# Attention kernel: moved copies and scalings, a bank for each score chunk, the last tiles by query halves, and a new order

### Which function is being tuned?

```python
# layer 0, x: (B=4, C=128, HW=256)
norm = (x - mean(x)) / sqrt(var(x) + 1e-5)            # per batch and channel
F, G, H = f_w @ norm + f_b, g_w @ norm + g_b, h_w @ x + h_b
att = softmax(F.T @ G)                                 # (256, 256) per batch
x1 = o_w @ (H @ att.T) + o_b + x
# layer 1
q, k, v = [x1; emb] @ Wq, [x1; emb] @ Wk, x1 @ Wv      # emb: 64 position features
o = softmax(q_h @ k_h.T * 0.25) @ v_h                  # 8 heads of 16
out = (o @ Wout + bout) + x1
```

### Which lines change?

- The bias additions, PSUM copies, scalings and bf16 splits are spread anew over VectorE, ScalarE and GpSimd, and each has its own semaphore. GpSimd issues four stack blocks instead of eleven; the others are issued by the queues of SyncE and ScalarE.
- `SCORE` names a bank for each of the 32 score chunks where there were two banks in turn, and all other bank tables are new.
- No tile is `DIRECT` any more: all 16 take the two rows that `shift` brings. The last `shift` stands ahead of the first store.
- The last two transposed tiles of batch 3 are exponentiated, multiplied and turned by halves of 128 queries (`last_exp`, `half_attend`, `half_turn`).
- x comes in four loads instead of three; batch 1's statistics and both normalisations stand ahead of the value weights on VectorE.
- The order in every engine's program is new.

The diff, cut to its core (semaphores' renaming is left out):

```diff
-DIRECT = ((3, 2),)
-FG, FG_SECOND = (3, 1, 1, 6), 7
-ENERGY, ENERGY_SECOND = (5, 3, 5, 2), 3
-ATT_T, VAL = (6, 4, 0, 5), (6, 5)
-FIRST, VALUE = (0, 3, 7, 7), (6, 1, 1, 6)
-WEIGHT_BANK, EMB_BANK, QK_FIRST, QK = 7, 4, (7, 5), (2, 7, 7, 5)
-SCORE, SCORE_T = (3, 2), (4, 6)
-MAX_T = (4, 1, 1, 1, 1, 0, 5, 2)
-OUT, LAST_OUT = (0, 2, 4), (0, 3)
-AV = ((0, 0), (1, 1), (0, 0), (1, 3))
-POOL_STACKS = ((0, 0, 0), (0, 0, 1), (0, 1, 0), (0, 5, 0), (0, 3, 0), (0, 2, 0), (1, 3, 0), (1, 4, 0), (1, 2, 0), (3, 3, 0), (3, 4, 0))
+F_BANK, G_BANK = (1, 4, 4, 1), (2, 1, 5, 0)
+ENERGY, ENERGY_SECOND = (0, 6, 2, 6), 2
+ATT_T, ATT_T_SECOND, VAL = (7, 6, 3, 1), 3, (1, 2)
+FIRST, VALUE = (0, 5, 3, 1), (7, 4, 3, 6)
+WEIGHT_BANK, EMB_BANK, QK_FIRST, QK = 5, 7, (3, 1), (1, 5, 5, 2)
+SCORE = (7, 1, 2, 0, 0, 2, 4, 5, 0, 6, 1, 7, 6, 1, 3, 2, 3, 1, 2, 3, 1, 3, 2, 1, 2, 1, 2, 1, 0, 2, 1, 0)
+SCORE_T = (2, 4, 4, 6, 4, 6, 4, 6, 4, 6, 4, 6, 4, 0, 3, 6)
+MAX_T = (5, 7, 7, 5, 5, 0, 5, 1)
+OUT, LAST_OUT = (6, 0, 3), (1, 4)
+AV = ((0, 0), (3, 3), (2, 2), (5, 0))
+AV_LAST = (2, 1)
+POOL_STACKS = ((1, 5, 0), (2, 2, 0), (2, 4, 0), (3, 1, 0))
...
+            for b in range(B):
+                sp.dma_start(x_sb[:, b, :], x[b]).then_inc(x_in[b], 16)
...
+            stack_block(sp, 0, 3, 0)
+            stack_block(sp, 0, 1, 0)
+            stack_block(sp, 0, 0, 0)
+            stack_block(sp, 0, 5, 0)
             stack_block(sp, 0, 3, 1)
...
+            scale_tile(1, 1)
+            part1_of_first(pool, pool.tensor_copy, 0)
+            scale_tile(2, 1)
+            first_rest(pool, 1)
             last_part(pool, 1)
-            pool_stack(1, 4)
+            scale_tile(3, 1)
+            pool_stack(1, 5)
             max_parts(pool, 0)
...
+            def last_exp(t, i):
+
+                c = TILES + t
+                act.wait_ge(scoreT_done, (B - 1) * T_CHUNKS + c + 1)
+                act.wait_ge(av_done, (B - 3) * T_CHUNKS + c + 1)
+                act.activation(probs[:, (B - 1) % 2, 1, t, :, i * HALF:(i + 1) * HALF],
+                               bank(SCORE_T[(B - 1) * T_CHUNKS + c], 2).rearrange("p k (j s) -> p (k j) s", j=2)[:, :, i * HALF:(i + 1) * HALF],
+                               ACT.Exp, scale=SCALE).then_inc(last_probs, 1)
...
             f_bias(0)
-            g_bias(0)
-            tile_exp(0)
-            val_copy(0)
-            tile_exp(1)
-            embed_copy()
             f_bias(1)
             g_bias(1)
-            attT_copy(0)
+            tile_exp(0)
+            tile_exp(1)
+            attT_tile(act, act.copy, 0)
+            val_copy(act, act.copy, 0)
             first_exp(1)
-            f_bias(2)
-            keys_part0()
-            g_bias(2)
-            first_part(1)
-            first_part(0)
-            attT_copy(1)
-            f_bias(3)
+            attT_copy(act, act.copy, 1)
+            stack_block(act, 0, 4, 0)
+            first_exp(2)
+            scale_tile(2, 0)
+            stack_block(act, 0, 2, 0)
             g_bias(3)
-            first_exp(2)
-            first_scale(2)
+            stack_block(act, 0, 5, 1)
+            stack_block(act, 0, 1, 1)
+            part0(act, act.copy, 1)
+            val_copy(act, act.copy, 1)
+            attT_copy(act, act.copy, 2)
+            part1(act, act.copy, 1)
             first_exp(3)
-            val_copy(1)
-            attT_copy(2)
-            first_scale(3)
-            stack_block(act, 1, 5)
-            attT_copy(3)
-            part0(2)
-            maxT_copy(0)
-            v_copy(0)
-            v_copy(1)
-            part1(2)
+            scale_tile(3, 0)
+            v_copy(act, act.copy, 0)
+            attT_copy(act, act.copy, 3)
+            stack_block(act, 1, 2)
+            maxT_copy(act, act.copy, 0)
+            part1(act, act.copy, 2)
+            stack_block(act, 2, 3)
             stack_block(act, 2, 1)
-            stack_block(act, 2, 4)
-            v_copy(2)
-            v_copy(3)
-            part0(3)
-            maxT_copy(1)
+            v_copy(act, act.copy, 2)
+            part0(act, act.copy, 3)
+            v_copy(act, act.copy, 1)
+            maxT_copy(act, act.copy, 1)
             second_exp(0, 0)
...
             dve.memset(warm[:], 0.0).then_inc(warm_ready, 1)
             norm_stats(0)
+            norm_stats(1)
             normalise(0)
+            normalise(1)
             value_weights()
-            norm_stats(1)
+            g_bias(0)
             norm_stats(2)
-            normalise(1)
             tile_max(0)
             tile_max(1)
+            tile_reciprocal(0)
+            scale_tile(0, 0)
+            tile_reciprocal(1)
+            scale_tile(0, 1)
             normalise(2)
+            first_max(1)
+            attT_tile(dve, dve.tensor_copy, 1)
+            f_bias(2)
             norm_stats(3)
-            tile_norm(0)
-            tile_norm(1)
-            first_max(1)
+            first_reciprocal(1)
             residual(0)
+            g_bias(2)
+            scale_tile(1, 0)
+            part0_of_first(dve, dve.tensor_copy, 0)
+            rest_of_first(0)
             normalise(3)
-            first_norm(1)
-            queries_part0()
+            part0_of_first(dve, dve.tensor_copy, 1)
             rest_of_first(1)
-            rest_of_first(0)
+            part1_of_first(dve, dve.tensor_copy, 1)
+            first_max(2)
             last_of_first(dve, 0)
             last_of_first(dve, 1)
-            first_max(2)
+            first_reciprocal(2)
             residual(1)
-            first_reciprocal(2)
+            embed_copy(dve, dve.tensor_copy)
+            qk_add(1)
+            f_bias(3)
+            second_max(0)
...
+            last_turn()
+            last_reciprocal()
+            last_norm()
+            half_turn(0)
+            half_reciprocal(0)
+            half_turn(1)
+            half_reciprocal(1)
+            half_norm(0)
+            half_norm(1)
+            half_turn_back(0)
+            half_turn_back(1)
+            half_finish(0)
+            half_finish(1)
 
...
-                take(SCORE[n % len(SCORE)], score_max, n + 1)
+                take(SCORE[n], score_max, n + 1)
                 for i in range(2):
-                    last = pe.matmul(bank(SCORE[n % len(SCORE)])[:, i * S:(i + 1) * S],
+                    last = pe.matmul(bank(SCORE[n])[:, i * S:(i + 1) * S],
...
+            def half_attend(t, i):
+
+                b = B - 1
+                if t == 0:
+                    take(AV_LAST[i], o_T_last, i + 1)
+                pe.wait_ge(last_probs, TILES * i + t + 1)
+                for j in range(PER):
+                    last = pe.matmul(bank(AV_LAST[i])[j * ROWS:(j + 1) * ROWS, 0:HALF],
+                                     v_sb[:, b, t, PER + j, :, :].rearrange("p i d -> p (i d)"),
+                                     probs[:, b % 2, 1, t, j, i * HALF:(i + 1) * HALF], start=(t == 0), stop=(t == TILES - 1),
+                                     tile_position=(0, j * ROWS))
+                if t == TILES - 1:
+                    last.then_inc(av_last, 1)
...
             value_weights()
             f_and_g(0)
+            f_and_g(1)
+            energy(0)
+            energy(1)
             values(0)
-            energy(0)
-            f_and_g(1)
-            embed_once()
+            attention_T(0)
+            f_and_g(2)
+            first_out(0)
             embed_first()
-            attention_T(0)
-            energy(1)
-            first_out(0)
-            f_and_g(2)
-            project(0)
-            f_and_g(3)
+            project_first()
             attention_T(1)
             energy(2)
             first_out(1)
+            embed_once()
+            f_and_g(3)
+            project(1)
+            attention_T(2)
+            values(1)
+            scores(0)
             energy(3)
-            project(1)
-            values(1)
-            attention_T(2)
-            project_v(0)
-            scores(0)
             scores(1)
             first_out(2)
             scores(2)
+            scores(3)
+            project_v(0)
+            project(2)
             attention_T(3)
-            scores(3)
-            project(2)
-            project_v(1)
             scores(4)
+            scores(5)
+            scores(6)
             transposed_max(0)
-            scores(5)
             first_out(3)
-            scores(6)
+            scores(7)
             project_v(2)
-            scores(7)
             project(3)
             scores(8)
-            project_v(3)
             scores(9)
-            scores_T(0, 0)
+            project_v(1)
             transposed_max(1)
...
             attend(2, 2)
             scores_T(3, 0)
+            scores_T(3, 1)
+            second_out(0)
             attend(2, 3)
-            scores_T(3, 1)
+            attend(3, 0)
             scores_T(3, 2)
+            scores_T(3, 3)
+            attend(3, 1)
             second_out(1)
-            scores_T(3, 3)
-            attend(3, 0)
-            attend(3, 1)
```

(188 more changed lines are left out.)

270 lines of the change are left out of this document (126 added, 144 removed).

### Where does the old version spend its time?

The page is one execution under the profiler, slowest core; times in us unless marked ns, Lnnn a source line. Parts: engine busy times, 40 slices in busy tenths (PEclk is TensorE's granted clock), DMA queues, the critical chain, the costliest instruction groups (busy, mean ns, idle before and its releaser), DMA issues.

```text
span 61.6 us, 1218 instructions
## 1 busy us (share of the span) xinstructions
PE 56.0 (91%) x420; PEld 36.5 (59%) x420; DVE 43.9 (71%) x103; ACT 38.1 (62%) x75; POOL 22.4 (36%) x44
## 2 busy tenths in 40 slices
PE   3997999999999999999997999999999999999430
PEld 1336978688868986877762464555655543465120
DVE  0047798059786899999899798989795977404930
ACT  0900557927988974384399466889596868496300
POOL 6111433000399009885854772202402212403410
PEclk9999999999999999999999999999999999999999
DMA  0599600000026736574372666120000200000222
GB/s 0 182 366 225 206 3 0 0 0 0 0 83 149 194 81 148 147 197 128 73 206 74 166 146 192 34 70 3 0 3 0 84 12 5 0 0 0 84 84 86
DMA packets 6471, 5.28 MB, mean 86 GB/s; under 512 B 834, under 2 KB 6018, under 8 KB 6466
## 3 DMA queue, kind: packets, MB, share of 16 engines
q1 hardware_dynamic: 4834, 2.92, 17.2%
q10 hardware_dynamic: 1200, 1.25, 7.2%
q0 software_dynamic: 432, 1.05, 6.7%
HBM read 1.51 MB, written 0.52 MB: 33 GB/s over the span
## 4 chain that ended last, share of the span: by engine, by line
PE 77%; DVE 11%; DMA 4%; issue 1%; POOL 1%; DVEq 0%
PE psum L900 13%; PE psum L845 12%; PE psum L879 9%; DVE neg_max L580 7%; PE psum L787 6%; PE psum L765 6%; PE psum L823 5%; DMA x_sb<-x 4%; PE psum L831 3%; PE psum L753 3%; PE psum L779 3%; PE psum L745 3%; PE psum L757 3%; PE psum L919 2%; PE psum L803 2%; PE psum L856 2%
## 5 line engine op out<-in xcount | busy, mean ns | idle before, releaser
L580 DVE TENSOR_REDUCE neg_max<-psum 128x2 f32<-128x512 f32 x32 | 20.8, 682 | 2.1 <-PE psum L845 1.9
L407 ACT ACTIVATE probs<-psum 128x1024 f32<-128x1024 f32 x16 | 15.8, 1018 | 4.1 <-PE psum L879 3.1
L845 PE MATMUL psum<-stack 96*128 96x256 bf16 x64 | 12.0, 275 | 0.7 <-DVE neg_max L580 0.3
L879 PE MATMUL psum<-stack 98*128 98x256 bf16 (+1 forms) x64 | 10.2, 273 | 0.1
L193 POOL DMA_DIRECT2D stack<-qk_part x11 | 7.0, 677 | 9.1 <-ACT qk_part L385 6.0
L900 PE MATMUL psum<-probs,v_sb 128*32 128x256 f32 x128 | 9.2, 387 | 0.0
L845 PEld LDWEIGHTS psum<-stack 96*128 96x128 bf16 x64 | 5.0, 98 | 5.8 <-DVE neg_max L580 4.2
L879 PEld LDWEIGHTS psum<-stack 98*128 98x128 bf16 (+1 forms) x64 | 5.9, 97 | 2.8 <-issue 1.4
L288 POOL TENSOR_TENSOR out_sb<-out_raw,x 128x256 f32<-128x256 f32 x3 | 2.2, 726 | 7.5 <-ACT out_raw L400 7.5
L278 POOL TENSOR_TENSOR rstd<-var_eps,neg_half 128x1 f32<-128x1 f32 x4 | 2.3, 576 | 6.4 <-DVE var_eps L489 6.4
L911 PE MATMUL psum<-warm 128*128 128x512 bf16 x10 | 3.7, 543 | 0.9 <-DVE warm L639 0.9
(11 more groups left out here) (86 smaller groups left out, 92.1 us busy)
## 6 DMA issues: line engine op xcount, KB each, us to landing
stack<-qk_part SPq DMA_DIRECT2D x10, 128.0 KB, 2.5
stack<-qk_part POOLq DMA_DIRECT2D x5, 128.0 KB, 2.7
out<-out_sb SPq DMA_DIRECT2D x4, 128.0 KB, 1.7
ws<-w_second ACTq DMA_DIRECT2D x1, 384.0 KB, 5.8
stack<-qk_part POOLq DMA_DIRECT2D x6, 64.0 KB, 2.3
stack<-qk_part SPq DMA_DIRECT2D x6, 64.0 KB, 2.4
stack<-qk_part ACTq DMA_DIRECT2D x3, 128.0 KB, 2.5
x_sb<-x SPq DMA_DIRECT2D x2, 128.0 KB, 2.8
```

The lines of the kernel that those rows point to most:

```text
L407: act.activation(probs[:, b % 2, c // TILES, c % TILES, :, :].rearrange("p j s -> p (j s)"), bank(at, 2).rearrange("p k n -> p (k n)"), AC ...
L580: dve.tensor_reduce(neg_max2[:, b, t, h:h + 2], bank(SCORE[n % len(SCORE)]).rearrange("p (h s) -> p h s", h=2), axis=AX.X, op=ALU.max, neg ...
L845: last = pe.matmul(bank(SCORE[n % len(SCORE)])[:, i * S:(i + 1) * S], q_stack[0:STACK, b, h + i, t * P:(t + 1) * P], k_stack[0:STACK, b, h ...
L879: last = pe.matmul(to, k_stack[0:rows, b, head, t * P:(t + 1) * P], q_stack[0:rows, b, head, :], start=True, stop=not direct)
```

### What were the times without the change?

| | before |
|---|---|
| time, median of two runs | 64.64 us |
| profiled execution's own time | 63.82 us |
| span of its profile | 61.6 us |
| TensorE (PE) busy | 56.0 us, 91% |
| VectorE (DVE) busy | 43.9 us, 71% |
| ScalarE (ACT) busy | 38.1 us, 62% |
| GpSimd (POOL) busy | 22.4 us, 36% |
| granted TensorE clock | full in all slices |

### What did the forecast say?

TensorE was taken to bound the kernel almost from end to end, broken by VectorE's maxima in the score stage. Terms of 0.84 + 1.4 + 0.4 = 2.6 us off 64.64 gave 62.0 us, range 60.2 to 64.0 us.

### Did it help?

Faster: a run takes 3.8% less time than it did.

The changed kernel takes 62.58 us (median of 11 runs, 61.52 to 62.95) against 64.54 us for the kernel before in the same series (10 runs). The medians are 1.96 us apart; the ratio is 0.9619, with a 95% interval of 0.9555 to 0.9682. A ratio and its interval compare only the runs within 1.5% of each kernel's fastest, while a median is that of all runs, so the two differ a little. The profiled execution took 62.32 us.

The account below looks back on a forecast made before the run.

Parts of the forecast that it names:

- a removed tile of a dearer kind: Chunk (3, 2) on TensorE's path: its four shift matmuls of 0.21 us leave the chain, 0.84 us off.
- banks and an earlier start of the maxima: Score stage: more banks let TensorE work on while maxima queue, and maxima can begin earlier; 1.4 us off.
- the split of the last tiles: End of the kernel: the last turn, 0.45 us, and its successors are halved; 0.4 us off.
- The earlier start: Batch 0's projections start some 2 us sooner, as the embedding product (1.06 us) and others move behind them; within the 1.4 us.
- The way to the slower side: Slower GpSimd scalings and copies delay batch 0's and 1's splits; maxima 2.5 us late, end 65.2 us; slower by over 2%: 0.08.

### Why was the prediction right in its time and wrong in part of its sum?

The kernel was forecast at 62.0 us, in a range of 60.2 to 64.0 us, and faster by over 2%; it took 62.58 us against 64.54 us, a ratio of 0.9619 (0.9555 to 0.9682). The sum was 0.84 us for a removed tile of a dearer kind, 1.4 us for banks and an earlier start of the maxima, and 0.4 us for the split of the last tiles. The first term was too small, the second was not there, and the third was right. That the total came out within 0.6 us is luck in part: with the sizes that the traces show, 1.27 us for the tile and 0.4 us for the split, the same sum gives about 63.0 us.

**The main cause: the direct tile is gone.** Of 16 tiles of transposed scores, one took its maxima by four further matmuls of 8 rows instead of two stacked rows. With this tile alone put back, the changed kernel took 63.58 us against 62.01 us, and its trace has 1.27 us more between the last transposed maximum and the last turn, all on TensorE's path. Taken out of the old kernel alone, it brought 0.86 us (ratio 0.9883, 0.9809 to 0.9957). The prediction counted the four added matmuls at 0.21 us, which gives 0.84 us. But the four score matmuls between them also slow down, from 0.11 to 0.22 us each, so that the tile takes 1.71 us against 0.49 us. The step that failed is this size: the price of the tile was read from the rows of the added instruction only, and not from the length of the whole tile beside an ordinary one.

**The banks and the new order bring nothing measurable by themselves.** The prediction put 1.4 us on TensorE running ahead while maxima queue, and on maxima that begin earlier. With the direct tile and the whole last tiles put back, and all banks, orders, moved copies and loads left as changed, the kernel took 64.49 us against 64.33 us for the old one (ratio 1.0003, 0.9948 to 1.0058). It is true that TensorE's weight loads now wait 1.2 us for maxima instead of 4.2 us. But the stretch from the first maximum to the last transposed one was 26.9 us and is 26.6 and 27.3 us in two profiles. VectorE is busy for 24.3 us of it before and for 24.5 us after, and waits for scores 1.9 us before, 1.8 and 2.4 us after: the waits taken off TensorE didn't become work done sooner on VectorE. New waits came with the order too, for stacked blocks, which stand in SyncE's queue behind a block of the next batch and behind a small load of maxima: weight loads waited for them 0.5 and 1.3 us in two profiles, and 0.9 to 1.9 us in those of three further kernels with this order. What these waits cost at the end wasn't tried, nor were the moved copies one by one.

The banks still are no side matter. Made to wait for the maximum of the chunk two before, as two banks would, the changed kernel took 65.89 us, 3.9 us more. The old order with a bank for each chunk wasn't tried. Nor is it shown that the order is worth nothing once the direct tile is gone: with whole last tiles and no direct tile the new order has a ratio of 0.9783 (0.9677 to 0.9889) and the old one 0.9883 (0.9809 to 0.9957), and in the old one a weight load waited 0.4 us for the load of the last maxima, which no weight load of the new one does.

**The earlier start.** The forecast was that batch 0's query and key projections start some 2 us sooner, and so the maxima. The clock of TensorE's first products differs from one execution to the next, so only profiles with the same start can be compared. With the first projection at 5.4 us in both, batch 0's projections start at 13.49 us instead of 14.35 us and the first maximum at 21.75 us instead of 22.77 us. The embedding product (1.06 us) left the path, but the two products that make batch 0's projections took 1.06 us each instead of 0.86 us; the rest of the 2 us had no row behind it. The 1.0 us at the first maximum isn't time saved. Ahead of the first scores TensorE has one energy product (0.87 us) and one value projection (0.45 us) less than before, 1.3 us together, and they stand among the scores now; behind the last transposed maximum it has one output product (0.43 us) and one value product of a tile (0.49 us) more. TensorE is busy for 55.8 us against 56.0 us: the same work in another order.

**The last tiles by halves** were put at 0.4 us, in the turn and what follows it. With them whole again the kernel took 62.64 us against 62.01 us, which by itself is within the noise. The traces show the gain: from the last transposed maximum to the end of all value products it is 6.74 us by halves and 6.76 us whole, and from there to the issue of the last store 2.35 us and 2.72 us. Size and place are right. The way is another than halved pieces: the steps behind the turn hardly get shorter, but VectorE turns the first half (from 55.42 us) while TensorE still multiplies the second (until 55.79 us).

**The way to the slower side** was that scalings on GpSimd hold up batch 0's and 1's splits and push the maxima 2.5 us. GpSimd's scalings took 0.93 us each, against 0.35 us on VectorE, yet with the same start the first maximum came 1.0 us earlier than before; this did not happen. The price of this way was misadded as well: 62.0 and 2.5 us make 64.5 us, no slower than before, and not 65.2 us.

### What carries over to other kernels?

Read the price of a special case from the length of the whole piece beside an ordinary one, not from the rows of its extra instructions: here 1.2 us instead of 0.84 us. Count a wait as time to be won only when what follows it gets shorter too; TensorE's waits for maxima shrank by 3 us, VectorE's work in that stage stayed at 24 us, and the stage stayed as long. An earlier milestone on a busy engine is a gain only if the same work stands ahead of it. An order and the number of its buffers belong together: with two banks' pace the new order lost 3.9 us, so try them as a pair against the old pair.

### What did the runs show of the hardware?

- Matmuls of 96 and of 8 contraction rows in turn, accumulating in one bank, follow each other every 0.215 us at 256 columns, where matmuls of 98 rows with a new weight load each follow every 0.11 us. The weight loads took 0.096 and 0.091 us. 0.11 us of columns and 0.10 us of load add up to 0.21 us, an estimate from these rows, as if the loads were no longer hidden; why was not tried. The Trainium skill, "TensorE: Matmul & The Clock Gate", section "The mechanism", says that a weight load overlaps running matmuls only when its row group differs. The slow pairs would fit that; the ordinary tile, whose four loads of 0.098 us use the same rows and are hidden all the same, doesn't.
- The point at which TensorE's clock rises moves from one execution to the next, with the same ten warm-up products ahead. They follow each other every 0.43 us at 512 columns, which is 1.2 GHz; matmuls of 256 columns later follow every 0.11 us, which is 2.4 GHz. In the first profile after the change all ten were slow, and the first projection started at 5.87 us. In the second the last two followed at 0.22 us, and it started at 5.42 us. The slice row of the granted clock shows full speed in the slices of the warm-up products in both, so the spacing has to be read. The Trainium skill, "TensorE: Matmul & The Clock Gate", section "What's actually happening", says that the transition differs between runs of the same kernel; the 0.45 us between these two traces agrees. At the end of batch 0's projections the two are 0.86 us apart (15.48 and 14.62 us), and at the last transposed maximum 0.16 us.
- One and the same stacking block took 2.3 us from its issue to its landing in one execution of the changed kernel and 3.8 us in another.
